# Small weight scales in PSUM, the score-bias product ahead of the first score, and a new division of the first tiles' preparation

## The diff under test

Three small intermediate results (`pool_unit`, the sum behind the score bias, the sum behind the value bias) move from SBUF into columns of `zero_bank`. The scaling of the score weights works in place in its PSUM bank, is cut into six parts and is put between the parts of the refinement of tile 0. TensorE turns the score weights before z of tile 0, multiplies the key bias (`fold_bias`) before the first score and not after it, and does `spread_top` between the two halves of the first score. VectorE scales the feed, key and value weights before the statistics of tiles 1 to 3 are refined; the refinement itself moves behind the first running sum of step 0. ScalarE makes z of tile 1 in place of GpSimd, and the statistics of tile 4 in place of VectorE. The orders of ScalarE, GpSimd and VectorE in steps -1, 0, 1 and 2 change accordingly; semaphore counts follow. The loop from k = 4 on has the same work in the same order.

```diff
         row_pow = small(328, 4, H)
         f_max = small(336, H, D // BLK)
         f_scale = small(352, H, D // BLK)
+        pool_unit = zero_bank[:, 368:368 + H]
+        att_bias_sum = zero_bank[:, 372:372 + H]
+        val_bias_sum = zero_bank[:, 376:376 + H]
...
         att_bias = sb("att_bias", [P, H])
         key_scale = sb("key_scale", [P, H])
-        pool_unit = sb("pool_unit", [P, H])
         key_bias_col = sb("key_bias_col", [P, H])
         val_bias = sb("val_bias", [P, H])
...
@@ -544,15 +546,15 @@
                 if k == FIRST:
                     fold_weights()
                 if k == -1:
+                    turn_weights(ATT, G[1])
                     turn_z(0)
                     turn_z(1)
-                    turn_weights(ATT, G[1])
+                    fold_bias()
                 if k == 0:
 
                     score(0)
-                    fold_bias()
+                    spread_top()
                     score(1)
-                    spread_top()
                     turn_weights(KEY, F[1])
                     pe.wait_ge(s_coef, 1)
                     turn_weights(VAL, G[3])
...
+                def normalise_second(j):
+
+                    if j == 0:
+                        act.wait_ge(z_coef, 2)
+                    ins = act.activation(z[:, 1, j], xs[:, 1, j], ACT.Identity, bias=z_bias[:, 1, j:j + 1], scale=rs[:, 1, 1, j:j + 1])
+                    if j == J - 1:
+                        ins.then_inc(z_done, 1)
+
...
@@ -728,64 +738,70 @@
                     act.wait_ge(s_wka_turned, 1)
                     copy(wka_t[:].rearrange("p h a -> p (h a)"), F[1][:], s_wka_t)
                     guess()
+                    sum_beta(KEY, 1)
                     normalise(0)
                     normalise(1)
                     normalise(2)
                     normalise(3)
                 if k == -1:
-                    sum_beta(KEY, 1)
+                    high(ATT, G[1])
                     z_high_turned(0)
                     z_high_turned(1)
-                    high(ATT, G[1])
                     early_sums(2)
                     early_means(2, 1)
                     early_squares(2, 2)
                     early_variances(2, 3)
-                    guess()
                 if k == 0:
                     weight(0)
                     weight(1)
+                    guess(1)
                     d_high()
+                    log_sum(0)
+                    high(KEY, F[1])
+                    for j in range(J):
+                        normalise_second(j)
+                    log_sum(1)
+                    high(VAL, G[3])
                     z_high_first()
-                    high(KEY, F[1])
-                    log_sum(0)
-                    high(VAL, G[3])
-                    log_sum(1)
+                    share(0)
+                    share(1)
                     sum_beta(VAL, 4)
+                    take_keys(0)
+                    high(FFN, F[1])
                     normalise(0)
                     normalise(1)
-                    share(0)
+                    take_keys(1)
                     normalise(2)
                     normalise(3)
-                    take_keys(0)
-                    high(FFN, F[1])
-                    share(1)
+                    early_sums(4)
                     z_high()
-                    take_keys(1)
                     guess()
+                    early_means(4, 5)
                 if k == 1:
                     weight(0)
                     take_keys(0)
                     weight(1)
                     bias_high()
+                    take_keys(1)
                     log_sum(0)
-                    take_keys(1)
+                    take_value()
+                    d_high()
                     share(0)
-                    d_high()
+                    early_squares(4, 6)
                     log_sum(1)
-                    take_value()
                     normalise(0)
                     normalise(1)
                     share(1)
                     normalise(2)
                     normalise(3)
                     z_high()
+                    early_variances(4, 7)
...
+            pool.memset(ones[:], 1.0).then_inc(s_bias_step, 1)
+            pool.memset(bias_rows[:], 0.0).then_inc(s_bias_step, 1)
...
-                pool.memset(ones[:], 1.0).then_inc(s_bias_step, 1)
-                pool.memset(bias_rows[:], 0.0).then_inc(s_bias_step, 1)
...
-                def normalise():
-
-                    wait(pool, z_coef, 2)
-                    for j in range(J):
-                        ins = pool.tensor_scalar(z[:, 1, j], xs[:, 1, j], rs[:, 1, 1, j:j + 1], z_bias[:, 1, j:j + 1], ALU.mult, ALU.add)
-                    ins.then_inc(z_done, 1)
-
                 if k == 0:
                     quantise(0)
                     dequantise(0)
                     quantise_feed()
-                    normalise()
                     scale_key_value()
+                    d_low(0)
                     z_low(1)
-                    d_low(0)
                     split_bias()
                     quantise(1)
...
+            def att_rows(s):
+
+                product = G[0][:].rearrange("p (h d) -> p h d", h=H)
+                if s == 0:
+                    dve.wait_ge(s_ln, 32)
+                    dve.wait_ge(s_wka_wk, 1)
+                    link(dve.tensor_tensor(product, product, gamma_row[:].unsqueeze(1).broadcast_to((P, H, D)), ALU.mult))
+                if s == 1:
+                    linked()
+                    link(dve.tensor_reduce(row_max[:, ATT], product, AX_X, ALU.max, apply_absolute_value=True))
+                if 2 <= s < 5:
+                    row_scales(s - 2, ATT, s_att_up)
+                if s == 5:
+                    dve.wait_ge(s_att_up, 1)
+                    for h in range(H):
+                        ins = dve.tensor_scalar(w_scaled[ATT][:, h, :], product[:, h, :], row_up[:, ATT, h:h + 1], None, ALU.mult)
+                    ins.then_inc(s_scaled[ATT], 1)
...
 
                 dve.wait_ge(s_key_bias, 1)
                 linked()
-                link(dve.scalar_tensor_tensor(pool_unit[:], row_up[:, FFN], X_SHIFT, row_dn[:, VAL], ALU.mult, ALU.mult))
+                link(dve.scalar_tensor_tensor(pool_unit, row_up[:, FFN], X_SHIFT, row_dn[:, VAL], ALU.mult, ALU.mult))
                 linked()
-                link(dve.tensor_tensor(key_bias_col[:], bias[:, KEY], pool_unit[:], ALU.mult))
-                dve.tensor_tensor(key_scale[:], row_dn[:, KEY], pool_unit[:], ALU.mult).then_inc(s_key_coef, 1)
+                link(dve.tensor_tensor(key_bias_col[:], bias[:, KEY], pool_unit, ALU.mult))
+                dve.tensor_tensor(key_scale[:], row_dn[:, KEY], pool_unit, ALU.mult).then_inc(s_key_coef, 1)
 
             def value_coefs():
                 dve.wait_ge(s_beta_sum, 2)
-                link(dve.tensor_tensor(bias[:, VAL], b_col[:, VAL], w_beta_sum[:, VAL], ALU.add))
+                link(dve.tensor_tensor(val_bias_sum, b_col[:, VAL], w_beta_sum[:, VAL], ALU.add))
                 linked()
-                dve.scalar_tensor_tensor(val_bias[:], bias[:, VAL], X_SHIFT, row_up[:, VAL], ALU.mult, ALU.mult).then_inc(s_coef, 1)
+                dve.scalar_tensor_tensor(val_bias[:], val_bias_sum, X_SHIFT, row_up[:, VAL], ALU.mult, ALU.mult).then_inc(s_coef, 1)
                 dve.wait_ge(s_coef, 2)
...
                         dve.bn_aggr(mean_var[:, r % GROUP, j, :], bn[:, r % GROUP, j, :]).then_inc(aggr_done, 1)
 
                 def take_early(t):
 
-                    dve.wait_ge(early_stat, 4 * (t - 1))
-                    dve.tensor_copy(mean_var[:, t], early[:, t]).then_inc(early_taken, 1)
+                    dve.wait_ge(early_stat, 2 * t)
+                    dve.tensor_copy(mean_var[:, t % GROUP], early[:, t]).then_inc(early_taken, 1)
...
                     radicand(1)
                     halve()
+                    att_rows(0)
                     for s in range(5):
                         refine(s)
+                        att_rows(s + 1)
                 if k == -1:
-                    att_rows()
+                    key_bias()
                     block_max(1)
                     block_scale(0, 1)
+                    low(ATT, G[1])
+                    block_scale(1, 1)
                     z_low(0)
-                    block_scale(1, 1)
+                    block_scale(2, 1)
                     z_low(1)
-                    block_scale(2, 1)
-                    key_bias()
-                    low(ATT, G[1])
+                    ffn_scales(0)
+                    score_coefs()
+                    ffn_scales(1)
                     tile_stats(1)
-                    ffn_scales(0)
+                    ffn_scales(2)
+                    other_rows()
                     tile_mean_var(1)
-                    ffn_scales(1)
                     take_early(2)
-                    ffn_scales(2)
                     radicand(0)
                     radicand(1)
```

(60 more changed lines are left out.)

## The computation

```python
xn = _layernorm(x)
# attention branch
h = _layer_norm(xn, gamma, beta)
keys = h @ Wk.T + bk
values = h @ Wv.T + bv
key_att = keys @ Wka.T + bka
keys_weight = jnp.exp(key_att / sqrt(256))
keys_weight = keys_weight / jnp.cumsum(keys_weight, axis=1)
pooled_keys = jnp.cumsum(keys_weight * keys, axis=1)
attn = pooled_keys * values
# feed branch: quantise to the grid by blocks of 32, and back
xd = dequantise(quantise(xn))
wd = dequantise(quantise(weight))
out = x + attn + (xd @ wd.T + bias)
```

## Baseline

| quantity | value |
| --- | --- |
| time, median of 3 (lowest to highest) | 425.88 us (425.69 to 426.94) |
| time of the profiled execution, its span in the trace | 426.67 us, 424.8 us |
| TensorE (PE) busy | 394.7 us, 93% |
| VectorE (DVE) busy | 384.2 us, 90% |
| GpSimd (POOL) busy | 382.0 us, 90% |
| ScalarE (ACT) busy | 330.8 us, 78% |
| mean granted TensorE clock | 0.972 of full speed |
| share of TensorE in the chain that ended last | 73% |

### Profiler output for the unedited kernel

One profiled execution on the slowest core, in us unless ns is written; L12 is line 12 of the kernel. 1 busy time (PEld: TensorE's weight loads), 2 busy tenths in 40 slices (PEclk: granted clock), 3 DMA queues, 4 the chain that ended last, 5 costly groups with the idle time before them and its releaser, 6 DMA issues.

```text
span 424.8 us, 7806 instructions
## 1 busy us (share of the span) xinstructions
PE 394.7 (93%) x2285; PEld 232.4 (55%) x2285; DVE 384.2 (90%) x790; ACT 330.8 (78%) x532; POOL 382.0 (90%) x216
## 2 busy tenths in 40 slices
PE   3568789799999999999999999999999999999996
PEld 3334435355556665556555665665655566666664
DVE  2979899999999999999999999999999998888675
ACT  4649656988788888888788888888788888888650
POOL 1679597999999999999999999999999999999952
PEclk9757989999999999999999999999999999999999
DMA  7907249687787888777767788877775556668642
GB/s 221 288 23 149 51 99 218 140 169 189 178 169 181 198 197 192 152 162 184 176 167 178 176 194 198 187 156 173 176 173 128 129 131 135 150 148 150 148 100 99
DMA packets 167475, 68.27 MB, mean 161 GB/s; under 512 B 133280, under 2 KB 167456, under 8 KB 167456
## 3 DMA queue, kind: packets, MB, share of 16 engines
q1 hardware_dynamic: 167456, 68.04, 69.4%
HBM read 18.22 MB, written 16.78 MB: 82 GB/s over the span
## 4 chain that ended last, share of the span: by engine, by line
PE 73%; DVE 4%; POOL 2%; issue 1%; DVEq 0%; ACT 0%; POOLq 0%; ACTq 0%
PE product L456 13%; PE product L454 13%; PE product L455 13%; PE result_bank L493 6%; PE result_bank L472 6%; PE result_bank L474 6%; PE result_bank L473 6%; PE turned L456 3%; PE turned L454 3%; PE turned L455 3%; PE result_bank L466 3%; DVE sums L1146 1%; DVE pooled L1160 1%; POOL attn L916 1%; DVE xs L1175 1%
## 5 line engine op out<-in xcount | busy, mean ns | idle before, releaser
L454 PE MATMUL product<-z_turned,w_hi 128*128 128x512 f16 x320 | 123.5, 386 | 9.6 <-DVE w_lo L1033 4.7
L455 PE MATMUL product<-z_turned,w_hi 128*128 128x512 f16 x320 | 123.3, 385 | 0.0
L456 PE MATMUL product<-z_turned,w_lo 128*128 128x512 f16 x320 | 123.3, 385 | 0.0
L1146 DVE TENSOR_TENSOR_SCAN sums<-w,zero_bank 128x512 f32<-128x512 f32 x64 | 77.3, 1210 | 0.6 <-issue 0.6
L1160 DVE TENSOR_TENSOR_SCAN pooled<-keys,zero_bank 128x512 f32<-128x512 f32 x64 | 76.9, 1202 | 0.1
L908 POOL TENSOR_TENSOR keys<-keys,w 128x1024 f32<-128x1024 f32 x32 | 75.7, 2367 | 0.0
L641 ACT ACTIVATE w<-product,att_bias,att_scale 128x512 f32<-128x512 f32 x64 | 49.7, 776 | 27.8 <-PE product L456 25.7
L701 ACT ACTIVATE z<-xs,z_bias,rs 128x256 f32 (+1 forms) x124 | 69.4, 588 | 2.0 <-DVE z_bias L1133 2.0
L473 PE MATMUL result_bank<-w_hi,d_turned 128*128 128x256 f16 x256 | 69.8, 273 | 0.0
L474 PE MATMUL result_bank<-w_lo,d_turned 128*128 128x256 f16 x256 | 69.8, 273 | 0.0
L472 PE MATMUL result_bank<-w_hi,d_turned 128*128 128x256 f16 x256 | 69.8, 273 | 0.0
(11 more groups left out here) (115 smaller groups left out, 653.7 us busy)
## 6 DMA issues: line engine op xcount, KB each, us to landing
xs<-in_L_attn_hidden_states SPq DMA_DIRECT2D x32, 512.0 KB, 4.7
result<-xs SPq DMA_DIRECT2D x31, 512.0 KB, 5.0
d_turned<-d_parts SPq DMA_TRANSPOSE x32, 4.7
result<-xs SPq DMA_DIRECT2D x2, 256.0 KB, 2.2
z_turned<-z_parts SPq DMA_TRANSPOSE x31, 4.5
wka_nat<-in_L_attn_Wka SPq DMA_DIRECT2D x1, 256.0 KB, 3.0
w_nat<-in_L_attn_Wk SPq DMA_DIRECT2D x1, 256.0 KB, 5.6
w_nat<-in_L_ffn_weight SPq DMA_DIRECT2D x1, 256.0 KB, 7.0
```

The lines of the kernel that those rows point to most:

```text
L454: pe.matmul(bank[:], w_hi[m][:, f, rows], turned[:, 0, :, f], start=(f == 0), stop=False)
L455: pe.matmul(bank[:], w_hi[m][:, f, rows], turned[:, 1, :, f], start=False, stop=False)
L456: last = pe.matmul(bank[:], w_lo[m][:, f, rows], turned[:, 0, :, f], start=False, stop=(f == H - 1))
L1146: dve.tensor_tensor_scan(sums[:, k % 2, h], w[:, k % 2, h], zeros, 0.0, ALU.add, ALU.add).then_inc(sum_done, 1)
```

## A guess before measuring

TensorE was taken to bound the steady loop, VectorE then GpSimd the start. Of 1.6 + 2.3 = 3.9 us off VectorE, about 3.2 count: 425.9 - 3.2 = 422.7 us, range 419.7 to 426.0 us.

## Timing with the edit

Change in run time: +0.48%.

The changed kernel took 428.06 us (median of 4, 427.35 to 429.13) against 425.87 us for the kernel before, a ratio of 1.0048 with a 95% interval of 1.0027 to 1.0070. It became slower by about 2.2 us. The profiled execution of the changed kernel took 427.35 us, the lowest of its four; that of the kernel before took 426.67 us. So the two traces are 0.7 us apart, less than the medians, and differences between events inside a trace are more to be trusted than its end. The ratios in this document are those on record; they are not exactly the quotients of the medians beside them.

A forecast was written before the change was run, and what follows sets the result against it.

The forecast's parts named there:

- TensorE bounds the loop, and only the start can move: Steady loop: TensorE busy 12.00 of 12 us from 96 to 108 us; the change only brings its saturation forward.
- ScalarE has room: Start: ScalarE, busy 8.06 of 12 us from 60 to 72, can take 2.2 us of z plus tile 4's sums and squares.
- 3.9 us leave VectorE, and 3.2 of them reach the end: Start: VectorE sheds 1.6 us of tile 4's statistics and 2.3 us of waits; about 3.2 us count at the end.
- the tiny operations: VectorE's two-column operations of 998 and 1740 ns: expected at some 200 ns with operand or result in PSUM, 2.3 us less.
- the limit up to about 70 us: Start: VectorE, busy 11.16 and 11.34 us in the slices from 60 to 84 us, limits first, GpSimd right after.
- the 3.4 us wait for the scaled weights shrinks, but most of it turns into a wait for z of tile 1: TensorE in the start: earlier scales shorten the 3.4 us wait; z must still be split and transposed before the second score.
- The way to the other side: Added ScalarE work delays GpSimd's chain by 2 us, nothing gained on TensorE: 427.9 us; chance of slower 0.12.

## Looking back

### Why the prediction was wrong

The prediction was a gain of 3.2 us, to 422.7 us; the kernel became 2.2 us slower. The main cause is that tile 4's statistics were moved to ScalarE. With them returned to VectorE and all else of the change kept, the kernel took 426.31 us against 426.48 for the kernel before (ratio 0.9999, 0.9983 to 1.0015), where the full change has 1.0048 (1.0027 to 1.0070).

The traces account for 1.2 us of the 2.2: the span of the full change is that much longer than the span with the statistics returned (425.6 and 424.4 us). Three other kernels that kept the statistics on ScalarE lost 1.1, 1.2 and 1.4 us. The rest of the 2.2 us rests on four executions, and the lower end of their interval (1.0027) is 1.15 us.

- **That TensorE bounds the loop, and only the start can move: right for the loss, not quite for a gain.** What was lost was lost before 96 us. But in the kernel before, and with the statistics returned, TensorE still stood for 0.5 to 0.6 us between 108 and 400 us, and the chain of work that ended last ran through VectorE from 98.7 to 117.6 us. With the statistics on ScalarE it stood for 0.01 us. So part of what an earlier start gives is lost again there.
- **That ScalarE has room: the step that failed, with the sign.** It was read from 60 to 72 us, where ScalarE was busy for 8.06 of 12 us. The squares of tile 4 run from 50.2 to 52.2 us, and there ScalarE works without a pause, from 48.1 to 58.5 us in the changed kernel; before, it did so from 49.0 to 56.1. VectorE waits 3.54 us for the logarithm behind the squares, where it had waited 1.13, and 0.40 us for the variances. From ScalarE's first logarithm of step 1 to the operation with which VectorE begins step 2, 14.30 us pass with the statistics on ScalarE and 12.03 without: 2.27 us. Moving the squares behind the second logarithm left the ratio at 1.0045; it is ScalarE's work and not its order. The other load added to ScalarE, z of tile 1, is not the cause of the loss: given back to GpSimd alone, the ratio was 1.0042.
- **That 3.9 us leave VectorE, and 3.2 of them reach the end: the first number was right, the second should have been near nothing.** VectorE lost 4.6 us of busy time (384.2 to 379.6), and the tiny operations fell from 998 and 1740 ns to 163 and 159. With the statistics back on VectorE its busy time is still 380.4 us, 3.8 less than before, and the time is that of the kernel before. VectorE was read as the limit up to about 70 us from a slice in which it was busy for 93% of the time. From 50 to 60 us it was busy for only 8.73 of 10 us, and in the changed kernel for 6.75: there it waits for ScalarE.
- **That the 3.4 us wait for the scaled weights shrinks, but most of it turns into a wait for z of tile 1: right, and the sum did not draw the consequence.** It shrank to 1.0 us, and TensorE then stood 3.4 us for the transposed z of tile 1. That z was there at 38.6 us; in the kernel before the score of tile 1 had started at 37.9. After this pause the granted clock, 1.00 from 36 to 38 us, was 0.56 and 0.59 from 38 to 42 us, so TensorE's first seven products of tile 1 followed each other by 0.40 to 0.43 us (1.2 GHz) and those from the ninth on by 0.22 us (2.4 GHz); in the kernel before the clock was 1.00 from 38 to 42 us. Splitting that z earlier cut the wait from 3.5 to 2.9 us without a measurable gain in the time (ratio 1.0002, 0.9988 to 1.0017).
- **The way to the other side** that was named, z of tile 1 and squares of tile 4 in ScalarE's order ahead of what GpSimd waits for, at 427.9 us, is partly what happened. The squares did it and z of tile 1 did not, and the first engine held up was VectorE. That 427.9 is so near the measured 428.06 is luck: at the end the traces give 1.2 us for all of the statistics, not 2. It had been taken for the less likely case, since ScalarE was thought to have room.

On the choice of the engine the Trainium skill, page "Perfetto Trace Analysis", section "Optimizing Scalar/DVE Operations", says that if VectorE is saturated, moving work to ScalarE may make sense. In the kernel before the condition was met where the statistics ran (VectorE busy for 9.76 of 10 us from 40 to 50 us), and the move still cost 2.27 us of that step: the work landed where ScalarE had no room, and VectorE had to wait for it.

Why the rest of the change brings nothing is seen when the trace with the statistics returned is set beside that of the kernel before. The scales are earlier, but z of tile 1 is later: ScalarE splits it behind both logarithms of step 0 and not ahead of them, GpSimd waits 2.48 us for that, and the transposition is issued 1.1 us later. The kernel before, and then the change with the statistics returned:

```profile
27.20 1.04 ACT L597 ACTIVATE z_parts<-z 128x1024 f16<-128x1024 f32 x1
31.07 2.13 POOL L901 TENSOR_TENSOR z_parts<-z,z_parts 128x1024 f16<-128x1024 f32 x1
33.28 2.02 SPq L339 DMA_TRANSPOSE z_turned<-z_parts  x1
```

```profile
31.06 1.04 ACT L599 ACTIVATE z_parts<-z 128x1024 f16<-128x1024 f32 x1
32.18 2.13 POOL L913 TENSOR_TENSOR z_parts<-z,z_parts 128x1024 f16<-128x1024 f32 x1 [2.48 <-ACT z_parts L599]
34.40 2.00 SPq L341 DMA_TRANSPOSE z_turned<-z_parts  x1
```

The score of tile 1 then starts 1.1 us later (39.05 and 37.93 us). Step 1 from its first logarithm on is 1.7 us shorter (12.03 against 13.73 us), steps 2 and 3 are 0.3 us longer, and 0.4 us are left at the end (spans of 424.4 and 424.8 us), less than the medians can show.

What stays open: moved alone in the kernel before, the statistics cost 1.95 us of step 1 but nothing that can be measured in the time (ratio 0.9999, 0.9981 to 1.0017); its trace is 0.6 us longer (425.4 against 424.8 us), which that interval allows. Between TensorE's transposition of the attention product of tile 2 and the same for the last but one the kernels with the statistics on ScalarE needed 327.1 us and the others 327.9. TensorE's pauses behind 108 us are 0.5 to 0.6 us of that. How early the start is does not decide it: one of the kernels with 327.9 us was 2.0 us ahead of another. Why the pauses go when the statistics move was not tried.

### What to carry to other kernels

Before work is moved to an engine, look at that engine's timeline in the very microseconds in which the work will run, and at what stands behind it in its order: a busy share from a neighbouring stretch said "room" where there was none. An engine that is 90% busy is not the limit if it waits at the moments that matter; 3.8 us taken from VectorE were worth nothing that could be measured. In a start of many dependent steps, measure the distance between two events of the same step: here it repeated to 0.01 us over four kernels, while whole executions of one kernel differed by 2 to 3 us.

### What the hardware showed that was not expected

Three of VectorE's operations on two columns were long for no reason of their own. In the kernel before each of the three ended with the GpSimd instruction that ran beside it. Its timeline, instructions of GpSimd and of VectorE:

```profile
28.07 2.04 POOL L850 TENSOR_TENSOR w_scaled<-w_gamma,row_up 128x512 f32<-128x512 f32 x2 [1.34 <-DVE row_up L984]
28.13 1.00 DVE L1049 SCALAR_TENSOR_TENSOR pool_unit<-row_up,row_dn 128x2 f32<-128x2 f32 x1
29.16 0.96 DVE L1051 TENSOR_TENSOR key_bias_col<-bias,pool_unit 128x2 f32<-128x2 f32 x1
...
38.59 1.97 POOL L876 TENSOR_TENSOR q<-z,q_mul 128x1024 fp8e4<-128x1024 f32 x1 [0.41 <-DVE q_back L1199]
38.83 1.74 DVE L1058 SCALAR_TENSOR_TENSOR val_bias<-bias,row_up 128x2 f32<-128x2 f32 x1
```

The value bias ended at 38.83 + 1.74 = 40.57 us, GpSimd at 38.59 + 1.97 = 40.56; the other two end with the two GpSimd instructions of 28.07 to 30.11 us. With one input in PSUM the key bias took 0.16 us beside a running GpSimd instruction:

```profile
24.13 2.04 POOL L866 TENSOR_TENSOR w_scaled<-w_gamma,row_up 128x512 f32<-128x512 f32 x2 [0.92 <-DVE row_up L995]
...
25.24 0.16 DVE L1068 TENSOR_TENSOR key_bias_col<-bias,zero_bank 128x2 f32<-128x2 f32 x1
```

The Trainium skill, page "SBUF — State Buffer", section "SBUF: two separate sides", says that VectorE and GpSimd share a pair of SBUF ports as an exclusive lock: a VectorE operation with two SBUF inputs and a GpSimd instruction that reads SBUF exclude each other, and the one that starts first keeps the pair for its whole length. These rows agree: 0.16 us with one input in PSUM, 0.96 to 1.74 us with two in SBUF. One operation of the kernel before does not fit as recorded: the sum of the value bias, with two inputs in SBUF, took 0.15 us from 38.65 us on, though the GpSimd instruction beside it is recorded from 38.59 us.

Only the key bias shows what PSUM does. `pool_unit` still reads two SBUF operands in the changed kernel; its 0.16 us (25.05 to 25.21) fall where the first of GpSimd's two scalings ends (they run from 24.13 to 26.17 us and are equally long). The value bias, 0.16 us from 35.60 us on, ran as GpSimd passed from one instruction to the next (the new one is recorded from 35.61 us). So that these two became short because of PSUM is not shown.

TensorE's clock in the start is not the same from run to run. From 14 to 26 us the granted clock was 0.57 on average in the changed kernel and 1.00 in the run in which only VectorE's product with the first value half stood later, though TensorE's order of work is the same in both. From 68 to 72 us it was the other way round, 1.00 and 0.67.
